# Interaction products copied out of PSUM bag by bag, and put in the top layer's order by SBUF-to-SBUF transfers two chunks ahead of it

### Which function is being tuned?

```python
x = relu(dense_x @ W_bot0 + b_bot0)              # 13 -> 512
x = relu(x @ W_bot1 + b_bot1)                    # 512 -> 256
x = relu(x @ W_bot2 + b_bot2)                    # 256 -> 64
pooled = vmap(_emb_bag_sum)(emb_tables, sparse_idx, sparse_off)   # 26 x 2048 x 64
T = concatenate([x[:, None, :], transpose(pooled, (1, 0, 2))], axis=1)   # 2048 x 27 x 64
Z = einsum('bik,bjk->bij', T, T)                 # 2048 x 27 x 27
li, lj = np.triu_indices(27, k=1)
z = concatenate([x, Z[:, li, lj]], axis=1)       # 2048 x 415
y = relu(z @ W_top0 + b_top0)                    # 415 -> 512
y = relu(y @ W_top1 + b_top1)                    # 512 -> 256
return sigmoid((y @ W_top2 + b_top2)[:, 0])      # 256 -> 1
```

### What was edited?

ScalarE and VectorE now copy each bag of a unit in one copy, 32 partitions by 26 x 2 x 4 elements, into a new buffer `pairs`, whose rows are the first feature of a pair and lie where they lay in PSUM. When a chunk is copied, SyncE issues 20 transfers (five for each of the four bags) from `pairs` to `z`, which put the pairs in the partitions that the top layer wants; each piece of them is 256 bytes long (2 halves x 32 samples). The columns of `z` are now ordered by bag, and the last activation puts them back in the samples' order. The top layer follows two chunks behind the interaction instead of one: chunks 0 and 1 have none beside them, and the top layers of chunks 6 and 7 come at the end. `x_sb` and `ge_lo` share the memory of `pairs`.

```diff
-        z = sb("z", [P, 2, NJ, 2, HCH])
+        z = sb("z", [P, 2, NJ, QUAD, 2, RUN])
+        pairs = sb("pairs", [P, 2 * T * 2 * RUN])
...
             do(0, 0, True, False)
-            with engine.Fori(0, NCH // 2 - 1) as i:
-                do(2 * i + 1, 1, False, False)
+            do(1, 1, True, False)
+            with engine.Fori(0, NCH // 2 - 2) as i:
                 do(2 * i + 2, 0, False, False)
+                do(2 * i + 3, 1, False, False)
+            do(NCH - 2, 0, False, False)
             do(NCH - 1, 1, False, True)
...
             banks = ps[:, (4 + 2 * par) * BANK:(6 + 2 * par) * BANK].rearrange("p (g h j) -> p h g j", h=2, g=SUB)
-            def z_of(bag):
-                return z[:, slot, :, :, col + bag:col + SUB * QUAD:QUAD].rearrange("p n h g -> p h g n")
+            dst = pairs[:, slot, :, :, u * SUB:(u + 1) * SUB].rearrange("p j h g -> p h g j")
             for bag in cs:
-                last = copy(z_of(bag)[0:FPAD], banks[32 * bag:32 * bag + 32, :, :, bag * T:bag * T + NJ])
-            last.then_inc(spare, 1)
-            for m in (1, 2, 3, 0):
-                if m == 0:
-                    eng.wait_ge(spare, unit + 1)
-                r = FPAD if m else FEA
-                n = len(range(1 + PAD + m, FEA, QUAD))
-                for bag in cs:
-                    first = bag * T + PAD + m
-                    last = copy(z_of(bag)[32 * m:32 * m + r, :, :, 0:n],
-                                banks[32 * bag:32 * bag + r, :, :, first:first + (n - 1) * QUAD + 1:QUAD])
+                rows_of = slice(FPAD * bag, FPAD * bag + FPAD)
+                last = copy(dst[rows_of], banks[rows_of, :, :, bag * T:(bag + 1) * T])
             last.then_inc(done, 1)
...
+            def shuffle(c):
+                slot = c % 2
+                sp.wait_ge(gram_act, UNITS * (c + 1) + 2)
+                sp.wait_ge(gram_dve, UNITS * (c + 1) + 2)
+                if c >= 2:
+                    sp.wait_ge(top_made, 7 * c - 3)
+                else:
+                    sp.wait_ge(zeros_ready, 2)
+                for bag in range(QUAD):
+                    at = FPAD * bag
+                    for m in range(QUAD):
+                        r, n = (FEA, NJ) if m == 0 else (FPAD, NJ - 1)
+                        sp.dma_start(z[FPAD * m:FPAD * m + r, slot, 0:n, bag].rearrange("p n h q -> p n (h q)"),
+                                     pairs[at:at + r, slot, PAD + m:PAD + m + QUAD * (n - 1) + 1:QUAD].rearrange(
+                                         "p n h q -> p n (h q)")).then_inc(shuffled[slot], 16)
+                    sp.dma_start(z[FEA:FPAD, slot, :, bag].rearrange("p n h q -> p n (h q)"),
+                                 pairs[at + FEA:at + FPAD, slot, 0:NJ].rearrange(
+                                     "p n h q -> p n (h q)")).then_inc(shuffled[slot], 16)
...
+            for c in range(NCH):
+                shuffle(c)
+                if c >= 2:
+                    answer_out(c - 2)
+            for c in range(NCH - 2, NCH):
+                answer_out(c)
...
 (VectorE; ScalarE has the same wait)
                 if not first:
-                    dve.wait_ge(top_made, 7 * c - 3)
+                    dve.wait_ge(shuffled[slot], 8 * MOVES * (c - slot))
...
 (ScalarE)
-                    copy_unit(act, a.copy, (0, 1, 2), spare_act, gram_act, c, slot, u)
-                    if u == UNITS - 2:
-                        for half in range(2):
-                            x = a.copy(z[D:P, slot, NJ - 1, half, :],
-                                       featT[D * half:D * half + D, bass.ds(c * HCH, HCH)])
-                        x.then_inc(x_placed, 1)
+                    copy_unit(act, a.copy, (0, 1, 2), gram_act, c, slot, u)
                     if u and not first:
-                        top_tile(c - 1, 1 - slot, u - 1)
+                        top_tile(c - 2, slot, u - 1)
+                for half in range(2):
+                    x = a.copy(z[D:P, slot, NJ - 1, :, half, :],
+                               featT[D * half:D * half + D, bass.ds(c * HCH, HCH)].rearrange("p (q b) -> p b q", b=QUAD))
+                x.then_inc(x_placed, 1)
...
 (TensorE)
                 if i == 0:
                     pe.wait_ge(x_placed, c + 1)
-                    pe.wait_ge(gram_act, UNITS * c + (UNITS + 2))
-                    pe.wait_ge(gram_dve, UNITS * c + (UNITS + 2))
+                    pe.wait_ge(shuffled[slot], 8 * MOVES * (c + (2 - slot)))
...
                     gram_unit(c, u)
                     if u and not first:
-                        top_tile(c - 1, 1 - slot, u - 1)
+                        top_tile(c - 2, slot, u - 1)
```

More of the change, by code:

```diff
@@ L48 @@
 UNITS = HCH // (SUB * QUAD)
+RUN = HCH // QUAD
+MOVES = QUAD * (QUAD + 1)
 GB = 2 * SUB * QUAD
@@ L66, in build @@
         wt0 = sb("wt0", [P, NJ, Y0])
-        z = sb("z", [P, 2, NJ, 2, HCH])
-        x_sb = sb("x_sb", [DENSE, B])
+        z = sb("z", [P, 2, NJ, QUAD, 2, RUN])
+        pairs = sb("pairs", [P, 2 * T * 2 * RUN])
         hid1 = sb("hid1", [P, H1 // P, CH])
@@ L75, in build @@
         loop = sb("loop", [P, 2 * NR + 16 * P + NR])
-        ge_lo = sb("ge_lo", [P, NB, P], BF16)
         eq_hi = sb("eq_hi", [P, NB, NB], BF16)
@@ L113, in build @@
         wt1 = wt1.rearrange("p (k n) -> p k n", n=Y1)
-        early = z[:, :, :, :, :].rearrange("p s n h b -> p (s n h b)")
+        x_sb, ge_lo = parts(pairs, B, NB * P // 2)
+        x_sb = x_sb[0:DENSE, :]
+        ge_lo = ge_lo.bitcast(BF16).rearrange("p (c l) -> p c l", l=P)
+        pairs = pairs[:, :].rearrange("p (s j h q) -> p s j h q", s=2, j=T, h=2)
+        early = z[:, :, :, :, :, :].rearrange("p s n b h q -> p (s n b h q)")
         wb0, wb1, wb2, hid0 = parts(early, H0, H0 // P * H1, H1 // P * D, H0 // P * CH)
@@ L170, in build @@
         gram_dve = sem("gram_dve")
-        spare_act = sem("spare_act")
-        spare_dve = sem("spare_dve")
+        shuffled = [sem("shuffled_a"), sem("shuffled_b")]
         x_placed = sem("x_placed")
@@ L199, in each_chunk, with copy_unit @@
             do(0, 0, True, False)
-            with engine.Fori(0, NCH // 2 - 1) as i:
-                do(2 * i + 1, 1, False, False)
+            do(1, 1, True, False)
+            with engine.Fori(0, NCH // 2 - 2) as i:
                 do(2 * i + 2, 0, False, False)
+                do(2 * i + 3, 1, False, False)
+            do(NCH - 2, 0, False, False)
             do(NCH - 1, 1, False, True)
-        def copy_unit(eng, copy, cs, spare, done, c, slot, u):
-            unit, par, col = UNITS * c + u, u % 2, u * SUB * QUAD
+        def copy_unit(eng, copy, cs, done, c, slot, u):
+            unit, par = UNITS * c + u, u % 2
             eng.wait_ge(gram_made, unit + 5)
             banks = ps[:, (4 + 2 * par) * BANK:(6 + 2 * par) * BANK].rearrange("p (g h j) -> p h g j", h=2, g=SUB)
-            def z_of(bag):
-                return z[:, slot, :, :, col + bag:col + SUB * QUAD:QUAD].rearrange("p n h g -> p h g n")
+            dst = pairs[:, slot, :, :, u * SUB:(u + 1) * SUB].rearrange("p j h g -> p h g j")
             for bag in cs:
-                last = copy(z_of(bag)[0:FPAD], banks[32 * bag:32 * bag + 32, :, :, bag * T:bag * T + NJ])
-            last.then_inc(spare, 1)
-            for m in (1, 2, 3, 0):
-                if m == 0:
-                    eng.wait_ge(spare, unit + 1)
-                r = FPAD if m else FEA
-                n = len(range(1 + PAD + m, FEA, QUAD))
-                for bag in cs:
-                    first = bag * T + PAD + m
-                    last = copy(z_of(bag)[32 * m:32 * m + r, :, :, 0:n],
-                                banks[32 * bag:32 * bag + r, :, :, first:first + (n - 1) * QUAD + 1:QUAD])
+                rows_of = slice(FPAD * bag, FPAD * bag + FPAD)
+                last = copy(dst[rows_of], banks[rows_of, :, :, bag * T:(bag + 1) * T])
             last.then_inc(done, 1)
@@ L297, in _, with answer_out @@
             answer = out.rearrange("a (h c b) -> a c h b", h=2, c=NCH)
-            for c in range(NCH):
+            def shuffle(c):
[16 more added lines that the diff above has]
+                                     "p n h q -> p n (h q)")).then_inc(shuffled[slot], 16)
+            def answer_out(c):
                 sp.wait_ge(top_read, 7 * (c + 2))
@@ L341, in _ @@
             pool.wait_ge(mlp_read, 7 * NCH + 1)
-            g.memset(z[32:D, :, NJ - 1], 0.0).then_inc(zeros_ready, 1)
+            g.memset(z[32:D, :, NJ - 1].rearrange("p s b h q -> p s (b h q)"), 0.0).then_inc(zeros_ready, 1)
         CONSTS = 8
@@ L482, in chunk @@
                 if not first:
-                    dve.wait_ge(top_made, 7 * c - 3)
+                    dve.wait_ge(shuffled[slot], 8 * MOVES * (c - slot))
                 for u in range(UNITS):
-                    if u % 2 == 0 and not (first and u == 0) and not (last and u == UNITS - 2):
+                    if u % 2 == 0 and not (first and slot == 0 and u == 0) and not (last and u == UNITS - 2):
```

(33 more changed lines are left out.)

### What does the profiler show before the change?

The page is one execution under the profiler, slowest core; times in us unless marked ns, Lnnn a source line. Parts: engine busy times, 40 slices in busy tenths (PEclk is TensorE's granted clock), DMA queues, the critical chain, the costliest instruction groups (busy, mean ns, idle before and its releaser), DMA issues.

```text
span 839.1 us, 16151 instructions
## 1 busy us (share of the span) xinstructions
PE 699.0 (83%) x4040; PEld 616.5 (73%) x4041; DVE 503.3 (60%) x1845; ACT 341.9 (41%) x1204; POOL 410.5 (49%) x432
## 2 busy tenths in 40 slices
PE   0588778888898989898989898967987888878978
PEld 0587767878787878787878787845876767767766
DVE  7756745656556565656565555776665565656530
ACT  0011111111112121211121122179998999989991
POOL 6777777777777777777777777600000000000000
PEclk9995655555558575757576767696999999999999
DMA  5111111111111111111111111000000000000000
GB/s 146 27 27 25 25 27 27 25 27 26 27 26 28 26 26 27 25 25 27 27 27 25 25 27 26 18 27 1 1 1 0 0 0 0 0 0 0 2 1 0
DMA packets 15917, 17.24 MB, mean 21 GB/s; under 512 B 7888, under 2 KB 9056, under 8 KB 15725
## 3 DMA queue, kind: packets, MB, share of 16 engines
q0 software_dynamic: 13312, 13.66, 8.6%
q1 hardware_dynamic: 2580, 3.27, 1.4%
HBM read 16.88 MB, written 0.01 MB: 20 GB/s over the span
## 4 chain that ended last, share of the span: by engine, by line
PE 37%; ACT 26%; POOL 15%; issue 13%; DVE 4%; DVEq 2%; DMA 2%; POOLq 0%; ACTq 0%
PE ps L691 22%; ACT z L228 17%; POOL loop L331 14%; ACT z L219 5%; PE ps L646 3%; PE ps L657 3%; PE ps L661 3%; PE ps L673 2%; DVEq L185 2%; ACT loop L564 2%; DMA loop<-tables,idx_slot 1%; DVE loop L449 1%; PE ps L620 1%; PE ps L618 1%; PE ps L263 1%
## 5 line engine op out<-in xcount | busy, mean ns | idle before, releaser
L331 POOL DMA_INDIRECT loop<-tables,idx_slot x416 | 404.8, 973 | 129.1 <-issue 122.6
L691 PEld LDWEIGHTS ps<-loop 128*128 128x128 f32 x1612 | 305.3, 285 | 62.3 <-issue 54.8
L691 PE MATMUL ps<-loop 128*128 (+1 forms) x1612 | 323.6, 376 | 27.4 <-DVE loop L449 15.3
L449 DVE TENSOR_SCALAR loop<-iota_l,bag_base,seg 128x128 f32<-128x128 bf16 x806 | 233.1, 377 | 110.1 <-issue 56.8
L228 ACT COPY z<-ps 32x40 f32<-32x40 f32 (+1 forms) x768 | 172.7, 225 | 9.8
L263 PE MATMUL ps<-moving,still 128*128 128x208 f32 x512 | 112.3, 368 | 21.3 <-ACT z L228 16.1
L263 PEld LDWEIGHTS ps<-moving,still 128*128 128x128 f32 x512 | 98.6, 206 | 33.6 <-ACT z L228 19.3
L646 PE MATMUL ps<-z,wt 128*128 128x256 f32 x384 | 89.5, 385 | 2.4 <-issue 2.4
L424 DVE TENSOR_SCALAR ge_lo<-iota_l,lo_slot 128x128 bf16<-128x128 bf16 x432 | 87.2, 301 | 4.6 <-DVE lo_slot L419 4.6
L646 PEld LDWEIGHTS ps<-z,wt 128*128 128x128 f32 x384 | 74.0, 194 | 11.9 <-issue 2.9
L519 ACT COPY featT<-ps 128x1024 f32 (+1 forms) x27 | 27.3, 1012 | 133.4 <-PE ps L673 133.4
(11 more groups left out here) (73 smaller groups left out, 393.1 us busy)
## 6 DMA issues: line engine op xcount, KB each, us to landing
loop<-tables,idx_slot POOLq DMA_INDIRECT x416, 2.4
wt<-Wt SPq DMA_DIRECT2D x1, 1536.0 KB
z<-Wb SPq DMA_DIRECT2D x1, 512.0 KB
loop<-Wt SPq DMA_DIRECT2D x1, 512.0 KB, 3.7
featT<-idx SPq DMA_DIRECT2D x1, 208.0 KB, 2.6
featT<-off SPq DMA_DIRECT2D x1, 208.0 KB
out<-loop SPq DMA_DIRECT2D x8, 1.0 KB
x_sb<-xT SPq DMA_DIRECT2D x1, 104.0 KB
```

The costliest lines, as they stand in the source:

```text
L331: g.indirect_dma_start(rows[:, par, k * D:(k + 1) * D], None, table_rows, bass.IndirectOffsetOnAxis(ap=idx_slot[:, par, k:k + 1], axis=0), ...
L449: last = v.tensor_scalar(member[:, s % 16, :], iota_l[:, :], bag_base[:, bass.ds(ks[s] * -1 + s, 1)], seg[:, par, bass.ds(ks[s], 1)], ALU. ...
L691: mm(ps[:, bass.ds(ks[s] * -D + (s * D + acc * BANK), D)], member[:, s % 16, :], rows[:, par, bass.ds(ks[s] * D, D)], start=False, stop=(s ...
```

### How long did it take before?

| | before |
|---|---|
| measured time, median of 3 | 841.37 us |
| span of the profiled execution | 839.1 us |
| TensorE matmul (PE) busy | 699.0 us (83%) |
| VectorE (DVE) busy | 503.3 us (60%) |
| ScalarE (ACT) busy | 341.9 us (41%) |
| GpSimd (POOL) busy | 410.5 us (49%) |
| first interaction matmul (L263) | at 551.44 us |

### Did it help?

The edit saved 7.7% of the run time.

The changed kernel took 777.61 us (median of 4 runs, 775.4 to 778.75) against 841.06 us for the kernel before (4 runs beside it): ratio 0.9235, 95% interval 0.9202 to 0.9267, so 63 us less.

The account below looks back on a forecast made before the run. ScalarE bounds the interaction stage before, mostly TensorE after: 551.4 us start, 31 for two chunks, 172 for six, 38 for the end make 792, plus 7 is 799 us, range 784 to 824.

Parts of the forecast that it names:

- What sets the pace before: Interaction stage before the change: ScalarE sets the pace, busy 18 to 19 us of every 20, TensorE 16 to 17.7.
- the number of copies: ScalarE's copying in the interaction stage: three copies of 208 elements replace fifteen of 40 to 48, 1.3 us a unit instead of 3.5.
- The period of a chunk: TensorE in chunks with a top layer: 12.6 + 11.2 + 3.8 + 1.0 = 28.6 us; six chunks take 172 us.
- The 7 us added for handovers and a late first transfer: Allowance on top of the 792 us sum, for handovers and a first transfer that may be late: 7 us.
- The two lone top layers: End of the interaction stage, nothing between: about 18 us each and 2 us of end, 38 us.
- the first two chunks: Two chunks without a top layer, paced by VectorE's staging: 3.9 us per two units, 31 us.
- The size of a large copy: Each 208-element ScalarE copy in the interaction stage: estimated 0.42 us, from a 295 ns copy and a 474 ns activation.
- The 145 us that ScalarE was to save: ScalarE in the interaction stage: 2.2 us freed in each of 64 units, about 145 us, most of it stopped by TensorE.
- The clock: Interaction stage: 0.5 where TensorE was half idle, 1.0 where full, so a fuller TensorE should not lose it.
- The transfers: DMA of a chunk: 2,688 packets of 256 bytes at 73 ns, about 12 us on 16 engines, under a chunk's 28.6.
- The feared 37 us a chunk: Slower-side case: short SBUF packets from one queue take three times that and set the pace, 882 us; slower had chance 0.10.

### Why was the prediction right in direction and too high in time?

**What sets the pace before: right.** The prediction read ScalarE as the limit of the interaction stage and TensorE as waiting. The trace bears it out: ScalarE was busy 218.0 of 232.9 us in the chunks with a top layer, and after the change TensorE was busy 156.8 of 157.5 us in the chunks with one.

**Why ScalarE was slow: not by the number of copies, as the prediction had it.** It counted three copies instead of fifteen. The main cause of the 63 us is another. Each of the old copies began in another group of 32 partitions than the copy before it (on ScalarE in the read, since its three bags took turns; on VectorE, with its one bag, in the write), and such a copy started only when its predecessor had ended, 0.235 us apart. With fifteen small copies kept on ScalarE, but a bag's five one after the other within its own 32 partitions, they started some 0.09 us apart, and only the first copy of the next bag waited for the end of the one before it; the fifteen took 1.75 us instead of 3.6, and the kernel took 778.8 us. With the very same fifteen copies taking turns between the groups they ran 0.23 us apart and it took 848.4 us, a little slower than the kernel before (ratio 1.0067). These copies read and write the same partitions, so copying from one group into another is not what costs. And the kernel before, with copies that stay in their own partitions, bag by bag (the products so land in other places than the top layer expects, and the last column group is left out), took 775.5 us (ratio 0.9186), without transfers and without the longer lag.

So the change pays because a unit has three such changes of group on ScalarE instead of fifteen: its three large copies still wait for each other, 0.52 us apart. The transfers matter because they carry the products across partitions in the copies' stead. The direction of the forecast was in part luck: merging a bag's copies also took away the turns between the groups, which the prediction did not look at; by its own reason, the number, fifteen copies should have stayed slow in any order.

The Trainium skill says this of VectorE ("VectorE: DVE Perf Modes", section "Two Vector instructions with no wait between them"): an instruction whose input or output starts in another quadrant, 32 partitions, than the last one that read or wrote the same memory is held. "A held instruction starts only when every earlier Vector instruction has finished." The traces agree for VectorE (0.25 us apart when the output's quadrant changes, 0.12 us when nothing does) and show the same on ScalarE, where the loop order alone decides between 1.75 and 3.48 us for fifteen copies. The skill's page "ScalarE: Activation LUTs", section "What ACT_TABLE_LOAD costs", has activations that follow each other overlap by about 93 ns. The copies here overlap by more, some 130 ns (records of 218 ns that start 0.09 us apart), and the measurement decides; that overlap is what the turns took away.

**The period of a chunk: the step that put the time out of the range.** The prediction added up the records of the timeline, 1.6 us a unit of products, 2.75 to 2.8 a first-layer tile, 1.9 and 1.0 for the others, to 28.6 us. But these records overlap: the next chain starts 0.16 us before the last one's record ends, so a tile that reads 2.75 us advances TensorE by 2.59 and a unit that reads 1.57 by 1.41. By the distances between starts a chunk is 8 x 1.41 + 4 x 2.59 + 2 x 1.73 + 0.95 = 26.1 us. The kernel before showed the same distances (699.68 to 702.27 us, 2.59 for a tile). The chunk took 26.25 us, six of them 157.5 us instead of 172, 14.5 us of the miss. The 7 us added for handovers and a late first transfer were the next: TensorE waited 0.7 us in those six chunks. The two lone top layers took 36.1 us instead of 38, the first two chunks 30.5 instead of 31, the start was 1.4 us later: 799.4 - 14.5 - 7 - 1.9 - 0.5 + 1.4 = 776.9, the profiled span.

**The size of a large copy: off without harm.** Estimated 0.42 us, measured 0.51 us on ScalarE and 0.52 us on VectorE. The 145 us that ScalarE was to save were 114.5 (its busy time fell from 341.9 to 227.4 us); the 2.2 us in each of 64 units that the prediction gave for it make 141, not 145, and the sum did not use it. ScalarE's 1.56 us a unit is still hidden behind TensorE; six copies a unit instead of three left the time at 779.1 us.

**The clock: right for this stage.** It was 0.5 and 0.57 in the kernel before between 570 and 580 us, after 15 us in which TensorE was busy for 6.75, and 1.00 in all three stretches after. That a full TensorE keeps the clock doesn't hold everywhere: in the gather stage of the kernel before it was busy 10.00 us of the 10 from 440 to 450 us at a clock of 0.50. In the interaction stage the clock did not set the pace: with the fifteen copies taking turns ScalarE was busy 146.7 of 158 us while the clock was 0.95.

**The transfers: right that they stay hidden, for a wrong reason.** The prediction took 73 ns for a packet and 12 us a chunk on the DMA engines. The queue's share rose from 1.4% to 4.8% of 16 engines: (0.048 x 776.9 - 0.014 x 839.1) x 16 = 409 us for 23,488 more packets (21,504 of them the pieces of 256 bytes), 17 ns each, 3.2 us a chunk. What takes time is issuing: twenty issues of about 0.76 us, 15.2 us a chunk on SyncE's queue, under 26.25. Only the last chunk's transfers, issued until 756.36 us, may have held up TensorE, which stood idle for 0.57 us ahead of that chunk's top layer at 757.66 us. The feared 37 us a chunk did not come. But with the top layer only one chunk behind, the same transfers stood open, TensorE waited 113.7 us for them in eight chunks, some 14 us each, and the kernel took 907.3 us, slower than the one before. The longer lag is thus the price of the transfers, not a source of the gain. The price is small: the end without products beside it grew by 11.9 us, but the second chunk has no top layer beside it in return, and the kernel with neither transfers nor the longer lag took 775.5 us, some 2 us less than the change.

**Left open.** The kernel before shows that a change of the read group alone is enough on ScalarE (within one piece its three copies write to the same group, and stood 0.23 us apart all the same), and a change of the written group alone on VectorE, which always reads partitions 96 to 127. Whether a change of the written group alone also holds ScalarE was not tried; the run that took turns changed both. So it is open, too, whether the old copies, which wrote across partitions, would have been faster in another order alone.

### What carries over to other kernels?

Where many small copies or other short instructions of ScalarE or VectorE set the pace, look whether the spacing of their starts equals the length of their records; if it does, try to order them so that those which start in the same 32 partitions, in input and output, follow each other, before merging them or moving data by other means: here that order alone was worth 70 us (848.4 against 778.8 us, with the kernel before at 842.6 and 844.5 us beside them). When a stage will be paced by TensorE after a change, take a chain's cost from the distance between two starts in a full stretch and not from the length of its record. A transfer that is out of the way needs an issuing queue with time to spare: count issues first and bytes second.

### What did the runs show of the hardware that was not expected?

- Short copies on one engine overlap or not by where they start: ScalarE's 40-element copies started some 0.09 us apart within one group of 32 partitions and 0.23 us apart across groups, with records of the same 218 and 219 ns. A mean duration in the groups tells nothing of this, the timeline does.
- ScalarE took 1.56, 1.58 and 1.75 us for the same 624 elements in three, six and fifteen copies, each time with a change of group only between the bags: the number cost next to nothing.
- Issuing an SBUF-to-SBUF transfer on SyncE's queue took about 0.8 us with 30 pieces of 256 bytes and 0.7 us with some 160.
- A packet of the transfers between two places of SBUF, nearly all of 256 bytes, took 17 ns of a DMA engine's time by the queue's share, against 73 ns a packet for the queue's loads before, which carry five times as much on average.
